# Identity, three low parts of w1 and one row copy at other places in a decoder-layer kernel

**Trace summary.** One profiled execution on the slowest core, in us unless ns is written; L12 is line 12 of the kernel. 1 busy time (PEld: TensorE's weight loads), 2 busy tenths in 40 slices (PEclk: granted clock), 3 DMA queues, 4 the chain that ended last, 5 costly groups with the idle time before them and its releaser, 6 DMA issues.

```text
span 304.0 us, 4452 instructions
## 1 busy us (share of the span) xinstructions
PE 262.0 (86%) x1518; PEld 148.6 (49%) x1518; DVE 234.8 (77%) x489; ACT 179.6 (59%) x255; POOL 84.4 (28%) x133
## 2 busy tenths in 40 slices
PE   0343489798499999999999999999998999999995
PEld 0333368566123333333323333334446888998975
DVE  3398669987459898999898989986566986969562
ACT  2447589554567677677786776786673805326150
POOL 5772013899523651202202102031021302010000
PEclk9996559999789999999999999999999999999999
DMA  4623103787555455141330000000000001010101
GB/s 101 159 79 95 44 18 101 225 256 215 185 139 138 118 142 144 47 122 47 79 115 12 0 2 5 0 2 2 2 2 1 0 2 52 1 54 0 52 2 52
DMA packets 17028, 21.37 MB, mean 70 GB/s; under 512 B 5238, under 2 KB 13774, under 8 KB 17006
## 3 DMA queue, kind: packets, MB, share of 16 engines
q1 hardware_dynamic: 16058, 19.37, 22.0%
q0 software_dynamic: 768, 1.57, 2.1%
q10 hardware_dynamic: 180, 0.15, 0.1%
HBM read 13.64 MB, written 6.29 MB: 66 GB/s over the span
## 4 chain that ended last, share of the span: by engine, by line
PE 58%; DVE 19%; issue 7%; ACT 6%; DMA 5%; POOL 4%; DVEq 0%; POOLq 0%
PE ps L1049 13%; PE ps L1017 12%; PE ps L1038 12%; PE ps L1137 4%; PE ps L1124 4%; DVE hid_lo L916 4%; PE ps L1113 3%; PE ps L1207 3%; DMA h<-in_L_tok_weight_dram,ids 2%; PE ps L1139 2%; PE ps L999 2%; DVE negmax L808 2%; PE ps L1064 2%; DVE X_both L886 2%; DVE z L717 2%
## 5 line engine op out<-in xcount | busy, mean ns | idle before, releaser
L808 DVE TENSOR_REDUCE negmax<-ps 128x1 f32<-128x512 f32 x192 | 123.0, 685 | 22.6 <-PE ps L1017 22.0
L637 ACT ACTIVATE prob<-ps 128x1024 f32<-128x1024 f32 x96 | 93.1, 1022 | 39.2 <-PE ps L1038 39.2
L1049 PE MATMUL ps<-prob,VU 128*32 128x512 f32 x384 | 51.1, 604 | 0.0
L680 ACT ACTIVATE parts<-ps,b 128x512 f32<-128x512 f32 x24 | 16.4, 684 | 36.3 <-issue 28.4
L1017 PE MATMUL ps<-KS,QS 112*128 112x512 bf16 x96 | 31.1, 389 | 2.5 <-DVE negmax L808 2.3
L404 POOL CAST mparts<-negmax 128x16 bf16<-128x16 f32 x12 | 2.4, 198 | 98.1 <-DVE negmax L808 70.8
L1137 PE MATMUL ps<-w_pair,hid_hi 128*128 128x384 f32 x96 | 28.8, 366 | 0.9 <-DVE hid_lo L916 0.9
L1038 PE MATMUL ps<-QS,KS 115*128 115x512 bf16 x96 | 26.4, 399 | 3.4 <-DMA QS<-mrows 3.1
L1017 PE MATMUL ps<-hid_lo,hid_hi 112*128 112x512 bf16 x96 | 28.9, 382 | 0.0
L1038 PE MATMUL ps<-hid_hi,hid_lo 115*128 115x512 bf16 x96 | 24.9, 379 | 0.3 <-DMA hid_hi<-mrows 0.2
L1139 PE MATMUL ps<-w_pair,hid_lo 128*128 128x192 f32 x96 | 24.1, 251 | 0.0
(11 more groups left out here) (149 smaller groups left out, 470.0 us busy)
## 6 DMA issues: line engine op xcount, KB each, us to landing
qk_parts<-parts SPq DMA_DIRECT2D x12, 384.0 KB, 3.7
hid_hi<-qk_parts SPq DMA_DIRECT2D x42, 64.0 KB, 2.2
hid_lo<-qk_parts SPq DMA_DIRECT2D x42, 64.0 KB, 2.2
QS<-qk_parts SPq DMA_DIRECT2D x35, 64.0 KB, 2.3
KS<-qk_parts SPq DMA_DIRECT2D x35, 64.0 KB, 2.2
out_dram<-h SPq DMA_DIRECT2D x4, 384.0 KB, 2.3
prob<-in_L_ffn_in_weight_dram SPq DMA_DIRECT2D x1, 576.0 KB, 6.1
w<-in_L_ffn_out_weight_dram SPq DMA_DIRECT2D x1, 576.0 KB, 4.9
```

What stands on the lines that cost most here:

```text
L637: act.activation(prob[:, kt, 2 * pair:2 * pair + 2, :], ps[:, 2 + 2 * pair:4 + 2 * pair, :], ACT.Exp).then_inc(p_ready, 1)
L680: act.activation(hid32[:, m, :], ps[:, 4 + m % 2, :], ACT.Gelu, bias=b1[:, m:m + 1]).then_inc(gelu_done, 1)
L808: dve.tensor_reduce(negmax[:, bass.ds(unit, 1), t, head].rearrange("p o -> p o"), ps[:, max_bank(TT * head + t, early), :], AX.X, ALU.max, ...
L1049: last = mm(ps[head * TILE_COLS:(head + 1) * TILE_COLS, 6, :], VU[g][:, kt, head, :], prob[:, kt, head, :], start=kt == 0, stop=kt == KT - 1)
```

**Timings so far.**

| quantity | value |
|---|---|
| median of 3 executions | 302.96 us (302.58 to 304.13) |
| profiled execution, its own time | 306.05 us |
| its span | 304.0 us |
| TensorE busy | 262.0 us (86%) |
| VectorE busy | 234.8 us (77%) |
| ScalarE busy | 179.6 us (59%) |
| GpSimd busy | 84.4 us (28%) |
| chain that ended last | TensorE 58%, VectorE 19%, issue 7%, ScalarE 6%, DMA 5%, GpSimd 4% |

**Task.**

```python
h = tok_weight[x]                                   # (4, 512, 192)
a = layernorm(h)
cs = round_pow2(abs(a).max((0, 1)) ** 0.35 / abs(qkv_w).max(0) ** 0.65)
qkv = (a / cs) @ (qkv_w * cs).T + qkv_b
q, k, v = split(qkv)                                # 12 heads of 16
h = h + softmax(q @ k.T * 0.25) @ v @ proj_w.T + proj_b
h = h + gelu(layernorm(h) @ w1.T + b1) @ w2
```

**Patch.** Three moves; no instruction is added or dropped. The identity matrices are made ahead of the wait for the token numbers instead of after the first four gathers. VectorE makes the low parts of jobs 5, 6 and 7 after batch 3's statistics, after the overall maximum and after the first `smooth_lo`, where they stood inside batch 2's statistics; TensorE's wait for all low parts moves from ahead of q and k to ahead of batch 0's v. In batch 3 ScalarE makes the last middle part after v's last tile instead of after its first, so the copy of the maxima's rows comes ahead of it.

```diff
         def _(gp):
+            gp.memset(ident[:, :], 0.0).then_inc(consts, 1)
+            gp.memset(ident16[:, :], 0.0).then_inc(consts, 1)
+            gp.wait_ge(consts, 2)
+            for m in (ident, ident16):
+                gp.affine_select(out=m[:, :], in_=m[:, :], compare_op=ALU.not_equal, fill=1.0,
+                                 base=0, pattern=[[-1, P]], channel_multiplier=1).then_inc(consts, 1)
             gp.wait_ge(ids_in, 16)
...
             gather(0)
-            gp.memset(ident[:, :], 0.0).then_inc(consts, 1)
-            gp.memset(ident16[:, :], 0.0).then_inc(consts, 1)
-            gp.wait_ge(consts, 2)
-            for m in (ident, ident16):
-                gp.affine_select(out=m[:, :], in_=m[:, :], compare_op=ALU.not_equal, fill=1.0,
-                                 base=0, pattern=[[-1, P]], channel_multiplier=1).then_inc(consts, 1)
             gather(1)
...
-                    if b in BY_POOL and t == 0:
+                    if b in BY_POOL and t == (TT - 1 if b == BATCH - 1 else 0):
                         middle(b, QKT - 1)
                     if b == BATCH - 1 and t == MAX_AFTER:
                         max_rows(0, 0, first=True)
...
-            REST_OF = {(0, 0): (0,), (0, 1): (1,), (0, 2): (2,), (1, 0): (3,), (2, 0): (4, 5), (2, 1): (6,), (2, 2): (7,)}
+            REST_OF = {(0, 0): (0,), (0, 1): (1,), (0, 2): (2,), (1, 0): (3,), (2, 0): (4,)}
...
                     largest(b - 1)
+            weight_rest(5)
             for c in range(2):
...
             dve.tensor_reduce(xmax[:, :], xmax_b[:, :, :], AX.X, ALU.max).then_inc(xmax_ready, 1)
+            weight_rest(6)
             dve.wait_ge(wpow_ready, 1)
...
             smooth_lo(0)
+            weight_rest(7)
...
-            pe.wait_ge(w_lo_done, WJ)
+            pe.wait_ge(w_lo_done, WJ - 3)
...
+                if b == 0:
+                    pe.wait_ge(w_lo_done, WJ)
                 for t in range(TT):
```

**Outcome.** New time over old: 0.9874, so faster.

In the first comparison the changed kernel took 299.87 us (299.49 to 301.0, four executions) beside 303.51 us for the kernel before: a ratio of 0.9874, 95% interval 0.9827 to 0.9920, or 3.6 us less (the interval is 2.4 to 5.3 us). A second comparison, with five executions of it and seventeen of the kernel before, gave 300.07 against 304.85 us: 0.9843, 0.9822 to 0.9864, or 4.8 us less (4.2 to 5.4). The ratio is not the quotient of the two medians, so a gain worked out from it can differ by a few tenths of a microsecond from their difference.

The account below looks back on a forecast made before the run. GpSimd, VectorE and ScalarE were taken to bound the opening, TensorE almost everything after the first scores. Terms 1.1 + 2.1 + 0.6 = 3.8 us, identity 0, gave 299.2 us, between 297.2 and 301.3.

Parts of the forecast that it names:

- Identity, counted as 0: Opening, GpSimd: made ahead of the gathers it fits the token-number wait; batch 0's gathers are issued no earlier, so 0.
- Low parts, counted as 1.1 us up to ScalarE's own high parts: Batch 2: without two low parts VectorE's shift comes about 2 us earlier; ScalarE's high parts then bind, leaving 1.1 us.
- Copy, counted as 2.1 us by the order: Before first scores: maxima's rows copied straight after the turn, DMA starting near 74.95 us instead of 77.02, 2.1 us.
- Another 0.6 us for a faster landing and for TensorE's clock: First scores: DMA ahead of batch 3's stores may land faster, and less TensorE idling may hold the clock; 0.6 us together.
- TensorE carries the gain to the end: After the first scores: TensorE stays busy and should carry the summed 3.8 us to the end.
- The slower side: First gather: identity exposes its 1.4 us while the copy's DMA, among key loads, lands no earlier; 303.3 us, slower chance 0.03.
- The last middle part did slip: Batch 3: the last store slips by an estimated 0.9 us, with slack before its loads are used.
- The sum of 3.8 us: Whole kernel: low parts 1.1, copy 2.1, landing and clock 0.6 us; chance of faster 0.85.

**Why the prediction was right, and where its sum was small.**

The main cause of the gain is the row copy's move: ScalarE copies the rows of unit 0's maxima out, and starts their DMA, ahead of its last middle part. With that move alone the kernel took 301.25 us against 304.48, 3.2 us less (3.5 by the ratio); the three low parts of w1 at their new places alone took 302.67 us, 1.8 us less; the identity ahead of the gathers alone took 304.41 us, no difference. The whole change took 3.6 us off in the first comparison and 4.8 us (4.2 to 5.4) in the larger one.

- **Identity, counted as 0.** Right. Batch 0's last gathered tile still reached VectorE at 12.70 us (12.71 before).

- **Low parts, counted as 1.1 us up to ScalarE's own high parts.** The mechanism was right: in the changed kernel batch 2's z starts at 27.56 us straight behind those high parts. From batch 1's z to batch 2's it is 5.57 to 5.58 us in the three profiles with the move and 6.66 to 6.77 us in the four without it whose batch 1 turned at the same rate: 1.1 to 1.2 us. (In the profile of before batch 1 turned faster and it was 6.08 us.) The measured 1.8 us has an interval, 1.0 to 2.6, that holds 1.1. In two of the three profiles with the move batch 2's turn took 1.10 us instead of 1.97, and batch 3's z came 0.8 us earlier for it. The turn of unit 0's maxima, at the end of this stretch, starts at 71.7 and 72.0 us in those two, at 72.7 us in the third and at 73.9 to 74.2 us in the five profiles without the move. Whether the move brings the faster turn about is open: with six useless turns put into the idle stretch ahead of batch 2's turn in the kernel before, 0.6 us was gained, but the profiled turn was no faster.

- **Copy, counted as 2.1 us by the order.** Against TensorE's turn of unit 0's maxima, which the copy waits for, the DMA's start moved by 2.0 us, as forecast, but with the move the DMA no longer ends the wait. ScalarE's queue also holds the last middle part, v's copies and the load of the exponential's table, and all of it has to pass before the first exponential. The table load came only 1.5 us earlier against the turn (4.98 to 3.5 us), and in the changed kernel the first exponential starts as that load ends (76.85 us). So this term was 0.6 us too large.

- **Another 0.6 us for a faster landing and for TensorE's clock.** This is the step that was too small. In the four profiles in which the first scores wait for the DMA, TensorE stood idle for 1.5 to 3.1 us ahead of them. The first four scores then took 1.02 to 1.87 us and the second four 1.95 us in all four, with the recorded clock at 0.50 (1.2 of 2.4 GHz) over most of these. From the first scores to the first weighted sum it was 4.2 to 4.8 us there and 3.6 us in the changed kernel: 0.6 to 1.2 us for the half rate alone, which the rows of before, four scores in 1.87 us beside 1.03 later, could have priced. With six useless products in that idle stretch and the old order kept, the kernel took 302.81 us against 304.65, 1.9 us less by the ratio (1.2 to 2.6).

- **What the copy's gain is made of.** The 1.5 us by ScalarE's queue and the 1.9 us that the useless products gained add up to the copy's 3.2 to 3.5 us, where 2.1 and 0.6 had been counted. Of the 1.9 us the profiles, one to a kernel, show 1.0: with the useless products the first weighted sum comes 9.24 us after the turn, with the old order and an earlier landing 10.25 to 10.35 us. What the rest is stays open. A late landing is a candidate that no run separates: in the profile of before, which had the first weighted sum at 12.22 us, the last three stores of q's and k's parts were issued from 76.86 us on, ahead of the rows' DMA at 77.02, and the first scores followed that DMA by 4.4 us; in the two profiles whose stores came 0.7 to 0.8 us behind it they followed by 2.8 to 2.9 us. With the copy moved the stores come at least 2.4 us behind it.

- **TensorE carries the gain to the end.** Right: from the first weighted sum on, every profile took 217.5 to 217.9 us.

- **The slower side.** It did not come. The identity was done at 1.9 us, ahead of the token numbers, and the copy's DMA landed soon enough that no wait for it is left. The last middle part did slip, ending 1.2 us later against the turn, but no score waited for its loads in the steps that follow.

The sum of 3.8 us met the first comparison's 3.6 us, and that closely partly by luck: the order was counted 0.6 us too large, the clock and the landing about 1.3 us too small, and the low parts' median lies 0.7 us above their term. The larger comparison's 4.8 us lies above the sum, as these sizes would have it.

On the Trainium skill: the page "TensorE: Matmul & The Clock Gate", section "HAM oscillation — how this bites in real kernels", says that a wait for a DMA between bursts of matmuls can leave each burst starting at the lower clock. The trace of before agrees: the first four scores took 1.87 us after a wait of 3.1 us for the DMA, and 1.02 us where TensorE had been kept busy. After a wait of 1.5 us, in the kernel with the identity moved alone, the first four still took 1.02 us and only the next four were slow.

**What to carry to other kernels.**

When a burst of TensorE work waits for a chain through another engine, price the wait twice: the idle time, and the half rate that the products behind it may run at, read from the same products elsewhere in the trace (here four scores in 1.87 us and in 1.03). A few useless products in the idle stretch are a cheap probe of the second part: here they gained 1.9 us, of which the profiles show 1.0. When an instruction is pulled ahead in a queue, ask what else in that queue must pass before the consumer starts: the DMA moved by 2.0 us and the table load, which decided, by 1.5.

**What the runs showed of the hardware.**

The recorded clock can miss the half rate. In the second profile of the whole change the clock's mean over the execution is 1.000, and the windows show 1.00 where the first of q's and k's products run:

```profile
40.00:43.00 3.00, 3.00 (x8) 2.48 (x8) 2.08 (x4) 2.74 (x5) 0.00 (x0) 1.00 0.02 5
```

Its timeline shows the same products starting 0.43 us apart up to 43.1 us and 0.23 us apart after it. In the profile of before they start 0.43 us apart too, and there the windows show 0.50 from 41 to 43 us. The second profile of the whole change:

```profile
41.83 0.63 PE L1210 MATMUL ps<-X_hi,qkvT_lo 128*128 128x512 f32 x1
42.26 0.63 PE L1210 MATMUL ps<-X_both,qkvT_hi 128*128 128x512 f32 x1
...
43.33 0.39 PE L1210 MATMUL ps<-X_lo,qkvT_hi 128*128 128x512 f32 x1
43.56 0.40 PE L1210 MATMUL ps<-X_hi,qkvT_lo 128*128 128x512 f32 x1
```

The Trainium skill, on the same page in "Seeing it yourself", warns that trace events of the clock have been seen to be unreliable; the trace agrees, 1.00 beside 0.43 us. The spacing of equal products was the safer reading here.

Executions of one kernel spread by more than some of the gains. Twenty-three of the kernel before, timed together, spread over 4.3 us (302.5 to 306.8) and twelve with the low parts moved alone over 2.5 us; six with the copy moved alone spread over 0.7 us, and the whole change over 1.5 us (four) and 0.6 us (five, 299.71 to 300.3). What narrows the spread was not tested, and the counts differ. One profile of before, 306.05 us, overstated the gain for this reason.
